# GpSimd sums four convolution taps as a tree in place of a chain

## The diff under test

The first four taps are added as (0+1) and (2+3), and then both together, in place of ((0+1)+2)+3. The number, the shape and the places of the additions in GpSimd's program stay. The second addition works within `prod` of tap 2, waits for the product of tap 3, and no longer for the first addition; the third waits for the second.

```diff
-            def sum_tap(g, k):
-
-                pool.wait_ge(conv_mul, g.count(TAPS, k + 1))
-                if k > 1:
-                    pool.wait_ge(pool_sum, g.count(3, k - 1))
-                pool.tensor_tensor(prod[:, g.of(2), 0], prod[:, g.of(2), 0], prod[:, g.of(2), k], ALU.add)\
+            def sum_taps(g, a, b):
+
+                if b == a + 1:
+                    pool.wait_ge(conv_mul, g.count(TAPS, b + 1))
+                else:
+                    pool.wait_ge(pool_sum, g.count(3, 2))
+                pool.tensor_tensor(prod[:, g.of(2), a], prod[:, g.of(2), a], prod[:, g.of(2), b], ALU.add)\
                     .then_inc(pool_sum, 1)
...
                 if in_groups(s, 1):
-                    sum_tap(t + -1, 1)
+                    sum_taps(t + -1, 0, 1)
                 if in_groups(s, 2):
                     up_h(t + -2)
                 if in_groups(s, 1):
-                    sum_tap(t + -1, 2)
-                    sum_tap(t + -1, 3)
+                    sum_taps(t + -1, 2, 3)
+                    sum_taps(t + -1, 0, 2)
```

## The computation

```python
# stage 1, seven taps; this is where the change acts
w   = tanh(einsum('blc,dck->bkdl', x[:, -L:, :], weights))   # L = 250
out = sum(xu * w, axis=1)          # xu: x shifted by 0..6 positions
h   = transpose(out)
# stage 2
h = h + attention(layernorm(h))    # causal, softmax over the queries
# stage 3
h = h + experts(layernorm(h))      # argmax gate, 128 -> 256 -> 128
```

## Where the time went without the edit

| | before |
|---|---|
| time, median of 3 runs | 352.62 us |
| profiled execution, its own time | 353.15 us |
| profiled execution, span | 351.4 us |
| TensorE matmul busy | 315.5 us (90%) |
| VectorE busy | 274.5 us (78%) |
| GpSimd busy | 257.7 us (73%) |
| ScalarE busy | 242.8 us (69%) |
| the 48 sums on GpSimd (line 536) | 60.2 us, mean 1254 ns |
| VectorE's 112 products (line 780) | 74.4 us, mean 667 ns |
| first part in steady state, one group | 13.15 us |

### Profiler output for the unedited kernel

The page is one execution under the profiler, slowest core; times in us unless marked ns, Lnnn a source line. Parts: engine busy times, 40 slices in busy tenths (PEclk is TensorE's granted clock), DMA queues, the critical chain, the costliest instruction groups (busy, mean ns, idle before and its releaser), DMA issues.

```text
span 351.4 us, 7014 instructions
## 1 busy us (share of the span) xinstructions
PE 315.5 (90%) x1711; PEld 226.1 (64%) x1711; DVE 274.5 (78%) x995; ACT 242.8 (69%) x713; POOL 257.7 (73%) x365
## 2 busy tenths in 40 slices
PE   7989999999999999999999988643999999999950
PEld 6446666666666666656656556442799999999940
DVE  0778899999999999999999997536577777777730
ACT  3667987887887887888887783631477777777720
POOL 4432858988988988988988987345777777777771
PEclk9999999999999999999999996895699999999995
DMA  5791011011011011011000000150136433333210
GB/s 144 227 301 34 1 30 54 17 51 55 17 51 54 18 53 52 16 54 53 9 31 23 10 31 22 37 125 16 52 94 159 110 101 100 102 100 86 61 38 0
DMA packets 28855, 22.77 MB, mean 65 GB/s; under 512 B 4243, under 2 KB 26390, under 8 KB 28688
## 3 DMA queue, kind: packets, MB, share of 16 engines
q1 hardware_dynamic: 24528, 14.03, 14.8%
q0 software_dynamic: 4288, 8.30, 7.1%
HBM read 13.42 MB, written 9.48 MB: 65 GB/s over the span
## 4 chain that ended last, share of the span: by engine, by line
PE 49%; POOL 23%; issue 9%; DVE 7%; ACT 5%; DMA 3%; SPq 1%; POOLq 0%; DVEq 0%; ACTq 0%
PE conv_bank L1150 8%; POOL routed L544 8%; POOL prod L536 5%; PE conv_bank L1273 5%; PE conv_bank L1300 4%; POOL norm L513 3%; POOL rows L513 3%; ACT m L632 3%; PE read_banks L1182 2%; PE read_banks L1273 2%; DVE prod L780 2%; PE y_bank L1173 2%; PE read_banks L1300 2%; PE conv_bank L1292 2%; PE y_bank L1192 2%
## 5 line engine op out<-in xcount | busy, mean ns | idle before, releaser
L1150 PE MATMUL conv_bank<-xT,tokw 128*128 128x500 f32 x224 | 108.3, 594 | 0.9 <-ACT xT L619 0.7
L571 POOL DMA_INDIRECT out_dram<-done_rows,tl x70 | 68.1, 973 | 22.6 <-issue 22.0
L780 DVE TENSOR_TENSOR prod<-conv_bank,xT 128x500 f32<-128x500 f32 x112 | 74.4, 667 | 7.0 <-ACT conv_bank L625 6.9
L544 POOL DMA_INDIRECT routed<-rows,row_at x64 | 63.7, 995 | 21.2 <-issue 20.9
L536 POOL TENSOR_TENSOR prod<-prod 128x500 f32<-128x500 f32 x48 | 60.2, 1254 | 9.6 <-DVE prod L780 7.0
L625 ACT ACTIVATE conv_bank<-conv_bank 128x500 f32<-128x500 f32 x112 | 62.2, 594 | 6.3 <-PE conv_bank L1150 6.1
L1150 PEld LDWEIGHTS conv_bank<-xT,tokw 128*128 128x128 f32 x224 | 37.7, 190 | 35.7 <-issue 21.9
L1023 DVE TENSOR_TENSOR res<-tl,b_s 128x128 f32<-128x128 f32 x70 | 20.5, 292 | 23.1 <-PE conv_bank L1273 9.0
L719 ACT ACTIVATE xs<-tl 128x128 f32<-128x128 f32 x70 | 33.8, 483 | 0.0
L632 ACT ACTIVATE m<-h_bank,norm 125x128 f32<-125x128 f32 x64 | 24.1, 457 | 9.1 <-POOL norm L515 9.1
L689 ACT ACTIVATE vs<-read_banks,rden 125x136 f32<-125x136 f32 x64 | 18.7, 375 | 14.4 <-DVE rden L864 14.4
(11 more groups left out here) (212 smaller groups left out, 781.4 us busy)
## 6 DMA issues: line engine op xcount, KB each, us to landing
tl<-routed SPq DMA_DIRECT2D x70, 65.5 KB, 1.9
x_in<-in_x_dram SPq DMA_DIRECT2D x16, 256.0 KB, 2.8
out_dram<-done_rows,tl POOLq DMA_INDIRECT x70, 2.3
w_s<-in_L_ffn_W_dram SPq DMA_DIRECT2D x1, 1024.0 KB, 6.2
w_s<-in_L_ffn_W_dram SPq DMA_DIRECT2D x2, 512.0 KB, 8.0
b_s<-in_L_ffn_b_dram SPq DMA_DIRECT2D x1, 1024.0 KB, 9.4
routed<-rows,row_at POOLq DMA_INDIRECT x64, 2.3
routed<-padding_rows SPq DMA_DIRECT2D x9, 65.5 KB
```

What stands on the lines that cost most here:

```text
L544: pool.indirect_dma_start(out=routed, out_offset=bass.IndirectOffsetOnAxis(ap=row_at[:, g.of(2), j:j + 1], axis=0), in_=rows[:, g.of(2), j ...
L571: pool.indirect_dma_start(out=out_rows, out_offset=bass.IndirectOffsetOnAxis(ap=tl[:, j.of(RING), TOKEN:ROW].bitcast(UINT32), axis=0), in_ ...
L780: dve.tensor_tensor(prod[:, g.of(2), k].rearrange("p (b t) -> p b t", b=PER), w, xT[:, g.of(2), :, k:k + L], ALU.mult).then_inc(conv_mul, 1)
L1150: pe.matmul(bank_of_tap(g, k), tokw[:, k, :], xT[:, g.of(2), :, TAPS - 1:TX], start=True, stop=True).then_inc(conv_mm, 1)
```

## Timing with the edit

The kernel now needs 0.65% less time.

| | before | after |
|---|---|---|
| time, median | 352.16 us (13 runs) | 350.29 us (13 runs) |
| ratio | | 0.9935, 95% interval 0.9914 to 0.9957 |
| profiled execution, its own time | 353.15 us | 350.47 us |
| profiled execution, span | 351.4 us | 348.7 us |
| instructions | 7014 | 6982 |

The kernel became faster by 0.65% by the ratio, which is 2.3 us (1.5 to 3.0). The ratio leaves out one slow run of the kernel after (354.11 us) and is not the quotient of the two medians, which lie 1.9 us apart.

What follows compares the result with a forecast made beforehand. The prediction took GpSimd to set the pace where the sums run; 352.6 us less 0.3 us for the second sum's dropped wait gave 352.3 us, range 351.5 to 353.3 us.

Steps and rivals of the forecast that it cites:

- GpSimd sets the pace where the sums run, and VectorE is ahead: In the stretch of the sums, GpSimd follows one instruction with the next through the whole group; VectorE's products come earlier.
- The earlier need for the product of tap 3: Second sum now needs VectorE's tap 3 product, done at 141.02 us; the sum begins at 143.20, leaving 2.2 us.
- a coincidence: A product, read as tap 6, ends at 144.59 us where the third sum begins; claimed that no GpSimd sum needs it.
- The slower end of about 360 us: If the third sum really waits for the late product: 1.25 us on each of some six loop passages; slower overall 0.11.
- the tree ends up to 0.6 us later: In the first groups, where GpSimd waits for products: sums end up to 0.6 us later, ahead of idle time.
- The second sum gains 0.04 us: Start of GpSimd's second sum: dropping its wait for the first returns 0.04 us per group, about 0.5 us at most.
- stays back to back at 2.64 us: GpSimd's second and third sums: the third still waits for the second, so the pair was to keep its 2.64 us.
- The sum, 352.3 us: Whole kernel: 352.6 - 0.3 = 352.3 us, no measurable change; chance 0.72 of staying within 0.2%.

## Review

### Why the prediction was wrong

The main cause of the measured gain is a wait instruction that stood by itself between two dependent additions on the engine that sets the pace. Rewriting the helper left each addition with one wait, which the addition carries itself. In two pairs of traces that took 0.08 to 0.11 us out of each of the 12 groups that GpSimd paces, together 0.9 to 1.3 us of a measured 2.3 us (1.5 to 3.0). The tree has no part in it that shows: the old chain with one wait for each sum measured 350.36 us, and the old chain with nothing but its two waits in the other order 349.96 us, against 350.29 us for the change and 352.16 us before. The tree with separate waits put back measured 351.68 us.

Point by point:

- **GpSimd sets the pace where the sums run, and VectorE is ahead.** Right. The group shortened from 13.15 to 13.04 us by what GpSimd saved (from 13.13 to 13.04 us in a second trace of each kernel).
- **The earlier need for the product of tap 3 does not hurt.** Right: it is done 2.1 us before the sum that needs it.
- **The chain of waits comes to the third sum from the product of tap 6, which no GpSimd sum needs: a coincidence.** Right: after, the third sum begins at about 143.00 us, before that product ends at 143.12. The slower end of about 360 us, which needed that wait to be real, did not come.
- **In the first groups, where GpSimd waits for products, the tree ends up to 0.6 us later, ahead of idle time.** Right in the first group of the second traces, where the first sum starts alike (10.77 us before, 10.73 after): its sums end at 16.09 us in place of 15.59. The idle time ahead of the next norm shrinks from 7.15 to 6.62 us, and that norm begins at 22.71 us, 22.74 before.
- **The second sum gains 0.04 us, by no longer waiting for the first.** The size was right (1.39 to 1.35 us), the reason was not. The chain in which the second sum still waits for the first gained the same 0.04 us once the addition carried that wait itself.
- **The third sum still waits for the second, so this pair of sums stays back to back at 2.64 us.** This step failed. The dependency stayed, but the wait moved from an instruction of its own to the addition, and the pair fell to 2.56 us. The chain of waits shows 0.13 us between the two sums before, and 0.06 us after. With a separate wait put back ahead of the third sum of the tree, the pair took 2.62 us and a group 13.09 us.
- **The sum, 352.3 us, and no measurable change.** With the missed 0.08 us the saving per group is up to three times what was counted, 12 x 0.11 = 1.3 us (0.9 us in the second pair of traces), where 0.5 us at most were allowed and 0.3 us taken. That is 0.6 to 1.0 of the 2.0 us by which the sum was off. Another 0.5 us is its start: 352.62 us was the median of three runs, and 13 give 352.16 us. The rest is open, as told below. The diff showed the cause: two waits ahead of a sum became one. It was read only for which product or sum each wait names.

The Trainium skill, "Perfetto Trace Analysis", section "Identifying Dependency Chains", says that an instruction that waits on several engines may have EventSemaphore instructions put ahead of it for the further conditions. The trace agrees: 32 records of that kind stood on the line of the second wait in the kernel before, where a sum had one wait on VectorE's products and one on GpSimd's own sums. The same page of the Trainium skill, section "Sequencer-only Instruction (DRAIN, etc)", says that the profile shows only the execution of an instruction that the sequencer runs alone, not its wait and not the spreading of its semaphore update. The trace agrees in that each record lasts 17 ns, while the instruction cost 0.04 us ahead of the second sum and 0.07 us ahead of the third.

What stays open is the rest of the gain. The paced groups account for 0.9 to 1.3 us in the two pairs of traces, and the medians moved by about 2 us in the change and in both chains that had no late separate wait. An earlier start (0.7 us) and a shorter wait on a row write (1.3 us) in the first trace after did not come back in a second one. Yet from the end of the paced groups to the end of that wait, both traces after are shorter than those before, 29.9 and 28.9 us against 30.9 and 30.5 us, and the two chains without a late separate wait took 30.0 and 29.5 us there. So most of the rest lies in that stretch; what shortens it no run shows.

The mean granted clock of TensorE differs between executions of one kernel, and with it the time. At a mean of 0.951 to 0.952, 18 runs of the kernel before have a median of 352.4 us and four of the kernel after 350.7 us (a fifth, of 354.1 us, is left out). At 0.960 to 0.962 it is 350.5 us (five of 29 runs) against 348.7 us (four of 12). So at these clocks the change is worth 1.7 to 1.8 us; at 0.945 to 0.946 it is 0.6 us, from only four runs before and two after. A mean of 0.960 or more comes more often without the late wait: in 14 of 37 runs of the kernel after and the two chains, against 6 of 41 of the kernel before and the tree with separate waits. What part of the gain that is, and whether the change brings it, no run here shows.

### What to carry to other kernels

On an engine that runs without a gap, look at how each wait is carried: here an addition carried one, and a further one stood ahead as an instruction of its own. Where an instruction needs two waits, let it carry the one that is met last, here by writing that one first; the order of two lines was worth as much as the whole rewrite (349.96 against 350.29 us). A wait implied by an earlier one on the same engine can go, as the waits on products ahead of the second and third sum did in the old chain with one wait for each sum (350.36 us), and a change that looks like a new dependency graph should be read for the number and the order of its waits too.

### What the runs showed of the hardware

A separate wait that is long met cost nothing measurable ahead of the next GpSimd instruction: 1.35 us from the first sum to the second with it and without it, and 2.57 us for the second and third sum with it, 2.56 to 2.57 us without. Such a wait cost 0.06 to 0.07 us between two dependent sums when it was the one met last: about 0.13 us from the end of one sum to the start of the next, against 0.06 to 0.07 us when the addition carried the wait.
